# Expert part of a MetaFormer block on one core: first fourteen pairs of images taken two at a time through mixing and layer norm

## What was changed

Pairs 0 to 13 become seven double units; pairs 14 and 15 stay single units. TensorE does the two mixings of a unit one after the other, into the two halves of one bank, and the four transposes of a unit in a row. Square, variance, power, normalisation, finish and store have one instruction for both pairs of a unit. The residual add stays one instruction per pair, but waits for both mixings of its unit, which share a bank. The scaled second weights and the GELU outputs get four slots in place of two, and the tiles of the layer norm hold two pairs in each of their two slots. The last two pairs get banks of their own for mixing and turns. The order on every engine is written out, and the loops of ScalarE and VectorE are gone. In the diff, longer stretches of removed lines, which stand in the kernel above, are left out, and so is the memset of the wider tile.

```diff
--- before.py
+++ after.py
@@ -36,7 +36,8 @@
 WARM_TURNS = 6
 W1_TOP, TINY = 512.0, 2.0 ** -100
 CAPACITY = float(-(-BATCH * TOK * 5 // (4 * E)))
-DEPTH = 4
+SLOTS = 4
+TWOS = (PAIRS - 2) // 2
 NS_STEPS = 3
 EPS_LN_C, EPS_LN_T = 1e-6, 1e-5
@@ -157,13 +158,13 @@
         e_num = sb("e_num", [1, BATCH * TOPK], i32)
         warm = sb("warm", [1, 1])
...
+        w2_s = sb("w2_s", [128, SLOTS, 2, TOPK, C])
+        h_s = sb("h_s", [128, SLOTS, 2, TOPK, TOK])
+        z_s = sb("z_s", [128, 2, 2, TOK])
+        zq_s = sb("zq_s", [128, 2, 2, 4, C + 1])
+        zv_s = sb("zv_s", [128, 2, 2, 4])
+        zr_s = sb("zr_s", [128, 2, 2, 4])
+        zn_s = sb("zn_s", [128, 2, 2, 2, 128])
         ps = ctx.enter_context(nc.psum_tensor("ps", [128, 8 * 512], f32))
@@ -189,9 +190,40 @@
         ps_b2 = bank(6)[:, 64:64 + PAIRS]
         ps_h = [ps[:, r * 1024:(r + 1) * 1024] for r in range(2)]
-        ps_y = bank(4)[:, 0:TOK]
-        ps_zc = bank(5)[:, 0:TOK]
-        ps_zt = [bank(6 + r)[:, 0:TOK] for r in range(2)]
+        last = range(PAIRS - 2, PAIRS)
+        y_bank, zt_bank, zc_bank = dict(zip(last, (4, 0))), dict(zip(last, (1, 2))), dict(zip(last, (3, 4)))
+        def of_bank(single, shared, i):
+            return bank(single[i])[:, 0:TOK] if i in single else bank(shared)[:, (i % 2) * TOK:(i % 2 + 1) * TOK]
+        def ps_y(i):
+            return of_bank(y_bank, 4, i)
+        def ps_zt(i):
+            return of_bank(zt_bank, 6 + (i // 2) % 2, i)
+        def ps_zc(i):
+            return of_bank(zc_bank, 5, i)
+        def unit_pairs(u):
+            return range(2 * u, 2 * u + 2) if u < TWOS else range(u + TWOS, u + TWOS + 1)
+        def unit(a, u):
+            i = unit_pairs(u)
+            return a[:, (i[0] // 2) % 2, i[0] % 2:i[0] % 2 + len(i)]
+        def unit_bank(ps_of, u):
+            i = unit_pairs(u)
+            if len(i) == 1:
+                return ps_of(i[0])
+            return bank(6 + u % 2) if ps_of is ps_zt else bank(5)
         s_const = sem("first_constants_loaded")
@@ -301,32 +333,6 @@
         def number_of(numbers, i, b, k):
             return numbers[(i % 2) * 2 * TOPK + b * TOPK + k]
...
         def per_c(ap):
@@ -351,10 +357,12 @@
                     for b in range(2):
                         sp.dma_start(tl_split[part * C:(part + 1) * C, hsl(j), b, :],
                                      tl_half[b * C:(b + 1) * C, part, hsl(j), :]).then_inc(s_split[j], 16)
-            for i in range(PAIRS):
-                sp.wait_ge(s_o, i + 1)
-                sp.dma_start(out_cm[:, i, :], xs[:, i, :]).then_inc(s_out, 16)
-            sp.wait_ge(s_out, 16 * PAIRS)
+            for u in range(TWOS + 2):
+                i = unit_pairs(u)
+                pairs = slice(i[0], i[-1] + 1)
+                sp.wait_ge(s_o, u + 1)
+                sp.dma_start(out_cm[:, pairs, :], xs[:, pairs, :]).then_inc(s_out, 16)
+            sp.wait_ge(s_out, 16 * (TWOS + 2))
         @block.tensor
@@ -570,48 +578,65 @@
             mm.then_inc(s_rp, 1)
-            def mix(i, r):
+            def mix(i):
                 pe.wait_ge(s_gelu, i + 1)
                 pe.wait_ge(s_w2s, i + 1)
-                if follows(i, 1):
-                    pe.wait_ge(s_z, i)
+                if i >= 2:
+                    pe.wait_ge(s_z, 2 * (i // 2))
                 for k in range(TOPK):
                     for b in range(2):
-                        mm = nc.tensor.matmul(ps_y[b * C:(b + 1) * C, :], w2_s[:, r, b, k, :], h_s[:, r, b, k, :],
-                                              start=(k == 0), stop=(k == TOPK - 1))
+                        mm = nc.tensor.matmul(ps_y(i)[b * C:(b + 1) * C, :], w2_s[:, i % SLOTS, b, k, :],
+                                              h_s[:, i % SLOTS, b, k, :], start=(k == 0), stop=(k == TOPK - 1))
                 mm.then_inc(s_y, 1)
...
+            def turn_z(u):
+                if 2 <= u < TWOS:
+                    pe.wait_ge(s_zn, u - 1)
+                for i in unit_pairs(u):
+                    pe.wait_ge(s_z, i + 1)
+                    for h in range(2):
+                        at = slice(h * HALF, (h + 1) * HALF)
+                        mm = nc.tensor.transpose(ps_zt(i)[:, at], z_s[:, (i // 2) % 2, i % 2, at], const("ident"))
                 mm.then_inc(s_zt, 1)
-            def turn_out(i, r):
-                pe.wait_ge(s_zn, i + 1)
-                if follows(i, 1):
-                    pe.wait_ge(s_o, i)
-                for h in range(2):
-                    mm = nc.tensor.transpose(ps_zc[:, h * HALF:(h + 1) * HALF], zn_s[:, r, h, :], const("ident"))
+            def turn_out(u):
+                pe.wait_ge(s_zn, u + 1)
+                if 1 <= u < TWOS:
+                    pe.wait_ge(s_o, u)
+                for i in unit_pairs(u):
+                    for h in range(2):
+                        mm = nc.tensor.transpose(ps_zc(i)[:, h * HALF:(h + 1) * HALF], zn_s[:, (i // 2) % 2, i % 2, h, :],
+                                                 const("ident"))
                 mm.then_inc(s_zc, 1)
             pe.wait_ge(s_rv, routed("b2_mix"))
...
+            numbers = expert_numbers(ON_PE, 1)
+            hidden(2, numbers)
+            mix(0)
+            hidden(3, numbers)
+            mix(1)
+            numbers = expert_numbers(ON_PE, 2)
+            for u in range(1, TWOS):
+                hidden(2 * u + 2, numbers)
+                turn_z(u - 1)
+                hidden(2 * u + 3, numbers)
+                if u >= 2:
+                    turn_out(u - 2)
+                mix(2 * u)
+                mix(2 * u + 1)
+                if u + 1 < TWOS:
+                    numbers = expert_numbers(ON_PE, u + 2)
+            mix(PAIRS - 2)
+            turn_z(TWOS - 1)
+            mix(PAIRS - 1)
+            turn_z(TWOS)
+            turn_out(TWOS - 2)
+            turn_z(TWOS + 1)
+            for u in range(TWOS - 1, TWOS + 2):
+                turn_out(u)
         @block.scalar
@@ -713,33 +738,41 @@
             nc.scalar.activation(top_t[:, 1:2], top_t[:, 0:1], ACT.Exp, scale=r_col[:, 5:6]).then_inc(s_ra, 1)
             nc.scalar.activation(warm[:, :], top_t[0:1, 0:1], ACT.Gelu).then_inc(s_warm, 1)
-            def gelu(i, r):
-                if follows(i, 2):
-                    act.wait_ge(s_y, i - 1)
-                for b in range(2):
+            def gelu(i, images=range(2)):
+                if i >= SLOTS and 0 in images:
+                    act.wait_ge(s_y, i + 1 - SLOTS)
+                for b in images:
                     act.wait_ge(s_h, 2 * i + b + 1)
                     for k in range(TOPK):
                         at = (b * TOPK + k) * TOK
...
+                        a = nc.scalar.activation(h_s[:, i % SLOTS, b, k, :], ps_h[i % 2][:, at:at + TOK], ACT.Gelu,
+                                                 scale=back_sel[:, 2 * i + b, k:k + 1], bias=b1_sel[:, 2 * i + b, k:k + 1])
+                if 1 in images:
+                    a.then_inc(s_gelu, 1)
+            def square_z(u):
+                act.wait_ge(s_zt, u + 1)
+                if 2 <= u:
+                    act.wait_ge(s_zv, u - 1)
+                nc.scalar.activation(unit(zq_s, u)[:, :, :, 0:C], unit_bank(ps_zt, u).rearrange("t (i a c) -> t i a c", c=C, a=4),
+                                     ACT.Square, scale=float(C) ** -0.5).then_inc(s_zq, 1)
             act.wait_ge(s_rv, routed("back_sel"))
-            over_pairs(act, turn)
+            gelu(0)
+            split_high(2 * GROUPS - 2)
+            gelu(1)
+            split_high(2 * GROUPS - 1)
+            gelu(2)
+            gelu(3)
+            for u in range(1, TWOS):
+                gelu(2 * u + 2, [0])
+                square_z(u - 1)
+                gelu(2 * u + 2, [1])
+                gelu(2 * u + 3)
+            for u in range(TWOS - 1, TWOS + 2):
+                square_z(u)
         @block.gpsimd
@@ -784,36 +817,42 @@
             ):
                 step(*at)
-            def scale_w2(i, r, numbers):
-                if follows(i, 2):
-                    pool.wait_ge(s_y, i - 1)
+            def scale_w2(i, numbers):
+                if i >= SLOTS:
+                    pool.wait_ge(s_y, i + 1 - SLOTS)
                 for b in range(2):
                     for k in range(TOPK):
                         e = number_of(numbers, i, b, k)
-                        a = nc.gpsimd.tensor_tensor(w2_s[:, r, b, k, :],
+                        a = nc.gpsimd.tensor_tensor(w2_s[:, i % SLOTS, b, k, :],
                                                     w2_all[:, bass.ds(e, 1), :].rearrange("f e c -> f (e c)"),
-                                                    of_pair(w_sel, 2 * i + b)[:, k:k + 1].to_broadcast([128, C]), ALU.mult)
+                                                    w_sel[:, 2 * i + b, k:k + 1].to_broadcast([128, C]), ALU.mult)
                 a.then_inc(s_w2s, 1)
-            def inverse_root_z(i, r):
-                pool.wait_ge(s_zv, i + 1)
-                if follows(i, 2):
```

(112 more changed lines are left out.)

## What the kernel has to compute

```python
x = x + _L0_conv_ref(_ln_c(x), ...)          # x: (32, 64, 16, 16)
t = _to_tokens(x)
t = t + _L0_ffn_ref(_ln_t(t), ...)
x = _from_tokens(t, x)

def _L0_ffn_ref(x, Wr, br, W1, b1, W2, b2, gamma, beta):
    B, S, D = x.shape                         # 32, 256, 64; E = 8 experts, F = 128
    logits = jnp.mean(x, axis=1) @ Wr + br
    ...
    top_w, top_i = jax.lax.top_k(rw_tok, K)   # K = 2, the same for all tokens of an image
    top_w = jax.nn.softmax(top_w, axis=-1)
    xf = x.reshape(N, D)
    h = jax.nn.gelu(jnp.einsum('nd,edf->enf', xf, W1) + b1[:, None, :], approximate=False)
    y = jnp.einsum('enf,efd->end', h, W2) + b2[:, None, :]
    w_dense = jnp.zeros((N, E), x.dtype).at[jnp.arange(N)[:, None], top_i].add(top_w)
    out = jnp.einsum('ne,end->nd', w_dense, y).reshape(B, S, D)
    return _layer_norm(out + x, gamma, beta)
```

## Baseline

| | us |
|---|---|
| median of 3 runs | 125.56 |
| lowest, highest | 124.17, 125.97 |
| the profiled execution's own time | 124.63 |
| its span in the profile | 122.3 |
| busy in the span: PE, DVE, ACT, POOL | 111.7, 80.3, 83.9, 69.4 |
| busy from 95 to 100 us: PE, DVE, ACT, POOL | 5.00, 3.11, 4.63, 4.12 |
| busy from 114.5 us to the end: PE, DVE, ACT, POOL | 2.20, 4.16, 0.77, 3.01 |

### Profiler output for the unedited kernel

The page is one execution under the profiler, slowest core; times in us unless marked ns, Lnnn a source line. Parts: engine busy times, 40 slices in busy tenths (PEclk is TensorE's granted clock), DMA queues, the critical chain, the costliest instruction groups (busy, mean ns, idle before and its releaser), DMA issues.

```text
span 122.3 us, 3932 instructions
## 1 busy us (share of the span) xinstructions
PE 111.7 (91%) x1409; PEld 89.3 (73%) x1409; DVE 80.3 (66%) x214; ACT 83.9 (69%) x218; POOL 69.4 (57%) x111
## 2 busy tenths in 40 slices
PE   6989999999999999999897999899999999999621
PEld 6878877889897998989786977565776577666310
DVE  1069999976335667978999553265676566755961
ACT  4247334666864287389987586999989999999310
POOL 2079999423000289290885000879878888778360
PEclk9999999999999999999999999999999999999996
DMA  3999400000000000000222445324211211121122
GB/s 80 279 323 272 108 0 0 5 0 8 5 0 8 0 5 0 5 0 0 44 47 61 96 101 107 70 46 104 71 49 45 85 44 48 43 75 57 43 86 86
DMA packets 9841, 7.66 MB, mean 63 GB/s; under 512 B 992, under 2 KB 9568, under 8 KB 9824
## 3 DMA queue, kind: packets, MB, share of 16 engines
q1 hardware_dynamic: 9824, 7.43, 22.6%
HBM read 3.23 MB, written 2.10 MB: 44 GB/s over the span
## 4 chain that ended last, share of the span: by engine, by line
PE 69%; DVE 13%; ACT 4%; issue 4%; DMA 3%; POOL 3%; SPq 1%; DVEq 0%; POOLq 0%
PE ps L448 11%; PE ps L581 11%; PE ps L535 10%; PE ps L373 7%; PE ps L494 5%; PE ps L390 4%; PE ps L411 4%; PE ps L601 4%; PE ps L382 3%; DMA xs<-in_x 3%; DVE var L823 3%; PE ps L457 3%; DVE tm L828 2%; PE ps L591 2%; POOL zr_s L803 2%
## 5 line engine op out<-in xcount | busy, mean ns | idle before, releaser
L757 POOL TENSOR_TENSOR rstd<-var,minus_half 128x8 f32<-128x8 f32 x16 | 27.3, 1726 | 12.0 <-DVE var L823 12.0
L723 ACT ACTIVATE h_s<-ps,b_sel,back_sel 128x256 f32<-128x256 f32 x64 | 31.1, 574 | 2.4 <-PE ps L535 1.9
L794 POOL TENSOR_TENSOR w_s<-w_all,w_sel 128x64 f32<-128x64 f32 x64 | 17.6, 307 | 12.0 <-DVE onehot_w L1042 10.7
L803 POOL TENSOR_TENSOR zr_s<-zv_s,minus_half 128x4 f32<-128x4 f32 x16 | 16.1, 1008 | 7.4 <-DVE zv_s L1060 7.4
L373 PE MATMUL ps<-consts,xs 128*128 128x128 f32 x128 | 17.2, 283 | 1.2 <-DMA xs<-in_x 0.7
L581 PE MATMUL ps<-h_s,w_s 128*64 128x256 f32 x128 | 17.3, 391 | 0.4 <-DVE b_mix L1045 0.3
L373 PEld LDWEIGHTS ps<-consts,xs 128*128 128x128 f32 x128 | 15.3, 191 | 2.7 <-DVE xs L929 0.9
L448 PE MATMUL ps<-V,T 64*64 64x65 f32 (+1 forms) x448 | 17.1, 221 | 0.1
L535 PE MATMUL ps<-tl_split,w_split 128*128 128x256 f16 x128 | 16.8, 273 | 0.0
L1053 DVE SCALAR_TENSOR_TENSOR z_s<-ps,b_mix,tl_cm 128x256 f32<-128x256 f32 x16 | 7.7, 484 | 13.7 <-PE ps L581 13.7
L625 ACT ACTIVATE sq<-ps 128x512 f32<-128x512 f32 x16 | 9.6, 597 | 9.6 <-PE ps L373 9.5
(11 more groups left out here) (126 smaller groups left out, 185.8 us busy)
## 6 DMA issues: line engine op xcount, KB each, us to landing
xs<-in_x SPq DMA_DIRECT2D x8, 256.0 KB, 4.7
tl_split<-tl_half SPq DMA_DIRECT2D x32, 64.0 KB, 2.1
out_y<-xs SPq DMA_DIRECT2D x16, 128.0 KB, 1.7
w_all<-in_w SPq DMA_DIRECT2D x3, 256.0 KB, 7.3
smalls<-in_smalls SPq DMA_DIRECT2D x1, 178.0 KB, 6.2
consts<-in_consts SPq DMA_DIRECT2D x1, 97.5 KB, 3.8
consts<-in_consts SPq DMA_DIRECT2D x1, 64.0 KB, 1.8
```

What stands on the lines that cost most here:

```text
L723: a = nc.scalar.activation(h_s[:, r, b, k, :], ps_h[r][:, at:at + TOK], ACT.Gelu, scale=of_pair(back_sel, 2 * i + b)[:, k:k + 1], bias=of_ ...
L757: nc.gpsimd.tensor_tensor(rstd[:, n, j, :], var[:, n, j, :], minus_half[:, 0:4 * HP], ALU.pow)\
L794: a = nc.gpsimd.tensor_tensor(w2_s[:, r, b, k, :], w2_all[:, bass.ds(e, 1), :].rearrange("f e c -> f (e c)"), of_pair(w_sel, 2 * i + b)[:, ...
L803: nc.gpsimd.tensor_tensor(zr_s[:, r, :], zv_s[:, r, :], minus_half[:, 0:4], ALU.pow).then_inc(s_zr, 1)
```

## Measured

Slower: a run takes 1.0% more time than it did.

| | before | after |
|---|---|---|
| median of 4 runs | 125.36 us | 126.39 us |
| lowest, highest | 124.17, 125.97 | 126.21, 126.79 |
| profiled execution: time, span | 124.63, 122.3 | 126.21, 124.2 |

The median before is that of the three runs above and a fourth one. The ratio is 1.0103, with a 95% interval from 1.0059 to 1.0147: the change makes the kernel 1.0 us slower, and that is clear of noise. It lies within 2%.

A forecast was written before the change was run, and what follows sets the result against it. The prediction took TensorE as never idle, ScalarE close behind. No gain in six rounds, 1.5 us lost at the start and first two rounds plus 0.9 in the tail, some 2.4 less a few tenths: 127.5 us, range 125.0 to 129.6.

The forecast's parts named there:

- a few tenths: Whole kernel: taken off the summed loss of 1.5 + 0.9, some 2.4 us, to reach the forecast.
- Rounds: the step that failed: Six rounds: TensorE's work falls from 4.94 to about 4.65 us, but waiting for adds costs 0.3; near 4.9, no gain.
- Where the gain of a round comes from: Rounds: one change fewer between 64-column mixing and full-width transposes saves 0.15 us of TensorE; the second mixing maybe as much.
- Start: Ahead of the rounds, hidden parts run two pairs early and wait for GELUs: 0.6 us lost, 0.9 in first two rounds.
- Tail: From the end of the fourteenth mixing to the last finish: 10.8 us, against 9.9 before.
- main term: Tail: pair 14 can't be mixed until both z of the last two are added, 1.2 us.
- second term: Tail: the last double unit needs a power of 8 elements, 1.73 us against 1.01, ahead of the two single ones.
- The rival: Mixings at 0.87 us, adds hidden: round 4.6 us, 2 us saved, free startup, 124.3 us; no chance of its own given.

The follow-up runs named there:

- both edits of the tail: The changed kernel with the banks of pairs 14 and 15 swapped and the add of pair 15 ahead of the sixth double unit's finish; 124.76 us, ratio 0.9948.

## Review

### Why the prediction had the side right, the size twice too large, and one step wrong

The forecast was 127.5 us, 2 us slower; measured were 126.39 us, 1.03 us slower (1.0103, interval 1.0059 to 1.0147). That the time lies this near is partly luck: a gain of 1.48 us in the rounds, which the forecast had as nothing, is set off in part by a tail 0.6 us worse than foretold, and "a few tenths" were taken off the sum with no row behind them.

**Main cause.** The expert part falls into a start (from the first GELU to the mixing of pair 3), five full rounds of two pairs, and a tail (from the mixing of pair 13 to the last VectorE instruction). The change moves each by about the same amount. In the profiled executions the five full rounds are 1.48 us shorter, the start is 1.50 us longer and the tail 1.47 us longer. The tail decides the sign, and in it the wait for one bank: pair 14 is mixed into the bank that pairs 12 and 13 share, and waits for both their adds. With only the banks of the last two pairs swapped, so that this wait is gone, the tail went from 11.36 to 9.82 us (before: 9.89), and the kernel took 124.97 us, 0.9972 of the kernel before (0.9940 to 1.0003). That one shared bank is worth 1.4 us, more than the whole loss; 0.25 us of the 1.54 in the tail is clock that came back with it.

**Rounds: the step that failed.** The prediction had a round of two pairs at about 4.9 us, no gain: TensorE's work falls to 4.65, but it stands 0.3 us for the two residual adds. The work was right, and the wait doesn't exist. The round took 4.65 us without a gap. The comparison of the wait with the work in front of it had its structure wrong and three sizes off. First the structure: the four transposes don't wait for both adds. Each pair's two wait for their own add (the wait stands inside the loop over pairs in `turn_z`, in the diff). By the forecast's own sizes the first add is done 0.68 us behind the mixings, before the 0.87 us of hidden part end, and the second at 1.16, before the first two transposes (0.37 us) end at 1.24. So the stall of 0.3 us doesn't follow even from them. Then the sizes:

```profile
92.03 1.05 PE L543 MATMUL ps<-tl_split,w_split 128*128 128x256 f16 x8
92.15 0.88 DVE L1092 SCALAR_TENSOR_TENSOR z_s<-ps,b_mix,tl_cm 128x256 f32<-128x256 f32 x2 [0.94 <-PE ps L589]
...
92.92 0.60 PE L601 MATMUL ps<-consts,z_s 128*128 128x128 f32 x4
```

In this timeline of the kernel after, the mixings end at 92.10 us by the chain of waits. The adds start 0.05 us later (0.20 was read from one add of the kernel before), the two take 0.88 us (0.96 were counted), so both are done at 93.03. The hidden part takes 0.98 us behind a mixing (0.87 were counted, its length behind a full-width transpose), until 93.08. So even a wait for both adds would have cost nothing. The 0.20 us belonged to the place where the row was read. In the kernel before, the adds outside VectorE's loop start 0.05 to 0.12 us behind their mixing, and the ten inside it 0.20 to 0.21. Here pair 1 (mixed by 81.09) is outside the loop, and pair 3 (mixed by 85.61) inside it, 0.21 us behind:

```profile
80.01 1.08 PE L581 MATMUL ps<-h_s,w_s 128*64 128x256 f32 x8
...
81.14 0.48 DVE L1053 SCALAR_TENSOR_TENSOR z_s<-ps,b_mix,tl_cm 128x256 f32<-128x256 f32 x1 [1.00 <-PE ps L581]
...
84.53 1.08 PE L581 MATMUL ps<-h_s,w_s 128*64 128x256 f32 x8
...
85.82 0.48 DVE L1053 SCALAR_TENSOR_TENSOR z_s<-ps,b_mix,tl_cm 128x256 f32<-128x256 f32 x1 [0.83 <-PE ps L581]
```

The change wrote the loop out, and the 0.15 us went with it. That the addresses taken from a register are what costs them fits, but wasn't tried.

**Where the gain of a round comes from: right.** The prediction put 0.15 us on one change fewer between the 64-column mixing and the full-width transposes, and as much again on the second mixing. With the turn out put back between the two mixings, five rounds took 24.65 us, against 23.25 with the change and 24.73 before: 0.28 us a round. The Trainium skill, TensorEngine Tiling (Array Packing), section Key Properties, says that changing the tiling mode drains the engine. The trace agrees with that, as far as lengths can show it: the first group of transposes behind a mixing takes 0.37 us for two, the next, behind transposes, 0.22, and a mixing behind another 0.87 (1.88 less 1.01).

**Start: right in size, and the cause is there only as a second limit.** Foretold were 1.5 us up to the second round, since hidden parts run further ahead and wait for GELUs of 1.93 us a pair; measured were 1.50 us by the end of the first. In the trace TensorE doesn't wait for a GELU in the start. The excess is 1.15 us of idle TensorE behind the last routing step (the kernel before, whose first work there is a mixing, has 0.33), most of it the reading of expert numbers into registers with no work queued in front, and 0.7 us for one more hidden part. With the numbers read ahead of the wait for that routing step the idle fell to 0.37 us and the start stayed at 11.65 us (11.67), since TensorE then waited for the GELUs of pairs 2 and 3. So two limits lie within 0.02 us of each other, and lifting the one that the trace shows gains nothing: the forecast named the other. The hidden part done early isn't lost, but it is repaid only in the tail.

**Tail: right in direction and in its main term, too small in all.** Foretold were 10.8 us against 9.9, measured 11.36 against 9.89. The wait of pair 14 for the shared bank was put at 1.2 us and took 1.07, and by the swap of banks (11.36 to 9.82 us) it is the term that matters. The power of 8 elements (1.64 us against 1.01) was named as the second term; with the banks swapped, the add of pair 15 put earlier and the power cut to the 4 elements of pair 12, so that the root of pair 13 is left out, the normalisation started only 0.25 us earlier than with the power of 8 elements, since VectorE's variance of pair 14 was next in line. Left out of the forecast was the clock: TensorE, busy for only 5.96 of the tail's 11.36 us, ran its last two turns out at a granted clock of 0.50, 1.2 GHz, and they took 0.69 us each instead of 0.44. Those 0.5 us are nearly all of the 0.56 by which the tail missed its forecast. The Trainium skill, TensorE: Matmul & The Clock Gate, section Part 1: The HAM clock gate, says that the share of the clock's pulses that a gate lets through, half or all, is set by how busy the engine has been recently. The trace agrees: the engine was busy 0.76 of the 2.40 us from 115.40 to 117.80, at full clock, and from 118.20 on the granted clock was 0.50. That the add of pair 15 stood 1.5 us in VectorE's queue looked like a cause and wasn't one: put ahead of the finish of pairs 10 and 11, it shortened the tail by 0.10 us.

**The rival** (mixings that stream at 0.87 us, adds that hide, 124.3 us) was right on the rounds and wrong on a start that costs nothing.

### What to carry to other kernels

Merging steps on engines that aren't the limit buys next to nothing by itself: here, of 1.48 us won in the rounds, all but 0.08 came from the order on TensorE, with two mixings of the same tile shape side by side. What such a merge costs sat at both ends of the pipeline, so cut the trace into start, rounds and tail and price each alone; the last units need buffers of their own at just the step that would otherwise wait for the merged one. When a wait is set against the work that should hide it, first read off which instruction waits for which, as here the first transposes needed one add and not two. Then take both lengths from the surroundings that they will have (inside or outside a loop, behind which kind of matmul): the 0.15 us and 0.11 us on either side are together nearly as large as the foretold stall of 0.3.

### What the runs showed of the hardware

- A pause of TensorE of 1.15 to 1.19 us at the start of the expert part was in some executions followed by a granted clock of 0.50 to 0.64 from 79.0 to 82.5 us (the profiles of the kernel with swapped banks and of the one with the mixings apart), and in others not (the kernel after, the one with the early add, the one with both edits of the tail and the one with the shorter power, with the same pause): two profiles of six. Where it fell, the start took 13.05 and 13.08 us instead of 11.63 to 11.67. With the pause cut to 0.37 us the one profile taken shows no fall.
- Eight 64-column f32 matmuls of 256 columns take 1.01 us when a group of full-width matmuls stands in front of them and 0.87 behind eight others of the kind; a hidden part of eight full-width matmuls takes 0.98 us behind a mixing and 0.87 behind full-width transposes.
- Reading eight expert numbers, those of two pairs, into registers ahead of the hidden part held TensorE for about 0.8 us when nothing was queued before it (1.15 against 0.37 us), and leaves no gap between matmuls when a mixing is running.
